# A routed expert layer: tile row and expert packed in one number, all numbers read into SyncE registers before the stage

### What does this kernel compute?

```python
# attention part
x = x + conv_ref(ln_c(x), ...)          # qkv 1x1, 5x5 depthwise, grouped 1x1, linear attention, projection, batch norm
# routed expert part
t = to_tokens(x)                        # 2048 tokens of 128
n = ln_t(t)
probs = softmax(n @ W_g)                # 8 experts
top_w, top_idx = top_k(probs, 2)
h = gelu(n @ w1[e] + b1[e])             # 128 -> 512, for every chosen expert e
y = h @ w2[e] + b2[e]                   # 512 -> 128
t = t + sum over the two chosen experts of top_w * y
x = from_tokens(t)
```

### Which lines change?

VectorE multiplies the clamped first row of each tile by 8 (`E`) and adds the tile's expert, so that `rtab` holds both; `etab` stays, for TensorE. SyncE reads the 39 numbers in five loads of up to eight ahead of the stage and keeps them all in registers; for each issue it computes row (number // 8) or expert (number % 8). Before, it read six entries of each of both tables at the start of every round of six tiles. The order of the issues and their waits are the same.

```diff
-            def load_tables(t):
-
-                held[:] = zip(*(nc.values_load_multi_w_load_instructions(
-                    tab[0:1, t:t + U], engines=[mybir.EngineType.SP], min_val=0, max_val=top,
-                    skip_runtime_bounds_check_because="the tables hold experts and rows of tiles only")[1]
-                    for tab, top in ((etab, E - 1), (rtab, DUMMY + (SPARE - 1) * P))))
-
-
-            load_tables(0)
+            for t in range(0, TILES, LOADED):
+                held.extend(nc.values_load_multi_w_load_instructions(
+                    rtab[0:1, t:min(t + LOADED, TILES)], engines=[mybir.EngineType.SP], min_val=0, max_val=(DUMMY + (SPARE - 1) * P) * E + E - 1,
+                    skip_runtime_bounds_check_because="the table holds rows of tiles and experts only")[1])
+
+            def load_rows(t):
+
+                sp.dma_start(xs[t % U], rows_d[bass.ds(held[t] // E, P), :]).then_inc(s_xl[t % U], 16)
+
+            def load_w1(t):
+
+                sp.dma_start(w1t[t % U], w1p[:, bass.ds(held[t] % E * (2 * F), 2 * F)]).then_inc(s_w1t[t % U], 16)
+
             sp.wait_ge(s_wl, 2 * E)
             sp.wait_ge(s_q1, CH)
-            for u in range(XB):
-                sp.dma_start(w1t[u], w1p[:, bass.ds(held[u][0] * (2 * F), 2 * F)]).then_inc(s_w1t[u], 16)
+            for t in range(XB):
+                load_w1(t)
             sp.wait_ge(s_fill, 16 * (E + 1))
             sp.wait_ge(s_sc, 16 * K * NT)
-            for u in range(U):
-                sp.dma_start(xs[u], rows_d[bass.ds(held[u][1], P), :]).then_inc(s_xl[u], 16)
-            for u in range(XB, U):
-                sp.dma_start(w1t[u], w1p[:, bass.ds(held[u][0] * (2 * F), 2 * F)]).then_inc(s_w1t[u], 16)
-
-            def load(t, u):
-                expert, row = held[u]
-
+            for t in range(U):
+                load_rows(t)
+            for t in range(XB, U):
+                load_w1(t)
+
+            for t in range(U, TILES):
                 sp.wait_ge(s_fT, t - U + 1)
                 sp.wait_ge(s_meta, t - U + 1)
-                sp.dma_start(xs[u], rows_d[bass.ds(row, P), :]).then_inc(s_xl[u], 16)
+                load_rows(t)
                 sp.wait_ge(s_L1, t - U + 1)
-                sp.dma_start(w1t[u], w1p[:, bass.ds(expert * (2 * F), 2 * F)]).then_inc(s_w1t[u], 16)
-
-            for t in range(U, TILES):
-                if t % U == 0:
-                    load_tables(t)
-                load(t, t % U)
+                load_w1(t)
@@ VectorE, the tables
-            v.tensor_scalar(rtab[:], tabs[:, 1], float(DUMMY + (SPARE - 1) * P), None, ALU.min).then_inc(s_tab, 1)
+            link(v.tensor_scalar(tabs[:, 1], tabs[:, 1], float(DUMMY + (SPARE - 1) * P), float(E), ALU.min, ALU.mult))
+            v.tensor_tensor(rtab[:], tabs[:, 1], tabs[:, 0], ALU.add).then_inc(s_tab, 1)
```

### What did one profiled run look like?

One profiled execution on the slowest core, in us unless ns is written; L12 is line 12 of the kernel. 1 busy time (PEld: TensorE's weight loads), 2 busy tenths in 40 slices (PEclk: granted clock), 3 DMA queues, 4 the chain that ended last, 5 costly groups with the idle time before them and its releaser, 6 DMA issues.

```text
span 267.1 us, 5828 instructions
## 1 busy us (share of the span) xinstructions
PE 198.3 (74%) x1869; PEld 173.4 (65%) x1869; DVE 188.7 (71%) x536; ACT 109.0 (41%) x241; POOL 153.6 (57%) x181
## 2 busy tenths in 40 slices
PE   0597999999969999398665050198897879889763
PEld 0344979998869999286443020097887879778562
DVE  3889979769998597987987920057786768875043
ACT  1473063603012033234897630066665657565000
POOL 3089930396989790000577777306787759776340
PEclk9999899999997999769987566559999999999757
DMA  6900058400134400000011136247686585751193
GB/s 178 363 0 1 2 199 373 158 0 4 26 132 159 158 4 0 10 2 0 31 50 52 59 99 199 63 146 227 192 277 194 188 283 180 243 180 44 60 324 116
DMA packets 22156, 33.24 MB, mean 124 GB/s; under 512 B 3400, under 2 KB 14192, under 8 KB 21344
## 3 DMA queue, kind: packets, MB, share of 16 engines
q1 hardware_dynamic: 17600, 26.10, 29.4%
q0 software_dynamic: 2272, 4.69, 5.4%
q10 hardware_dynamic: 2256, 2.10, 2.4%
HBM read 16.91 MB, written 6.73 MB: 89 GB/s over the span
## 4 chain that ended last, share of the span: by engine, by line
PE 33%; DVE 22%; SPq 16%; issue 9%; DMA 9%; POOL 6%; ACT 3%; ACTq 0%; POOLq 0%; DVEq 0%
PE ps L1058 15%; SPq L395 7%; SPq L393 5%; POOL expert_rows L450 5%; PE ps L1011 4%; DMA ar_t<-expert_rows 4%; DVE w2p L744 4%; SPq L370 4%; PE ps L1085 2%; PE ps L1299 2%; DVE ar_ln L739 2%; PE ps L1111 2%; DMA ar_ln<-in_x_tok 2%; DMA ar_qf<-rank_rows 2%; DVE ar_u L715 2%
## 5 line engine op out<-in xcount | busy, mean ns | idle before, releaser
L319 POOL TENSOR_TENSOR ar_t<-bandf,pwt 128x640 f32<-128x640 f32 (+1 forms) x48 | 53.2, 1149 | 30.2 <-PE ps L1058 18.2
L1058 PE MATMUL ps<-ar_x,ar_t 128*128 128x128 f32 (+2 forms) x480 | 58.6, 283 | 2.7 <-DVE ar_x L721 1.9
L1058 PEld LDWEIGHTS ps<-ar_x,ar_t 128*128 128x128 f32 x480 | 57.7, 200 | 4.4 <-issue 4.4
L450 POOL DMA_INDIRECT expert_rows<-ar_t,rt x32 | 31.2, 974 | 38.6 <-ACT ar_t L595 30.0
L463 POOL DMA_INDIRECT rank_rows<-ar_t x39 | 38.3, 981 | 23.2 <-ACT ar_t L488 12.1
L1011 PE MATMUL ps<-ar_ln 128*128 128x128 f16 x468 | 34.5, 226 | 0.0
L1011 PEld LDWEIGHTS ps<-ar_ln 128*128 128x128 f16 x468 | 31.2, 102 | 0.5
L1231 PE MATMUL ps<-cst,ar_t 128*128 128x128 f32 x39 | 12.3, 317 | 23.7 <-DMA ar_t<-expert_rows 23.6
L972 DVE SCALAR_TENSOR_TENSOR ar_t<-ar_t 128x512 f16<-128x512 f32 x39 | 27.0, 692 | 1.3
L964 DVE SCALAR_TENSOR_TENSOR ar_ln<-ps,ar_ln 128x128 f16<-128x128 f32 x39 | 11.1, 286 | 23.0 <-ACT ar_ln L488 21.3
L488 ACT ACTIVATE ar_kv<-ps 128x512 f32<-128x512 f32 (+1 forms) x20 | 11.2, 596 | 39.6 <-PE ps L1073 22.0
(11 more groups left out here) (136 smaller groups left out, 343.1 us busy)
## 6 DMA issues: line engine op xcount, KB each, us to landing
ar_ln<-w1p SPq DMA_DIRECT2D x39, 256.0 KB, 2.7
ar_t<-expert_rows SPq DMA_DIRECT2D x39, 65.0 KB, 2.4
wraw<-in_w SPq DMA_DIRECT2D x1, 2048.0 KB, 8.4
ar_qf<-in_w1r SPq DMA_DIRECT2D x2, 1024.0 KB, 5.3
wraw<-in_w SPq DMA_DIRECT2D x2, 1024.0 KB, 5.4
bandf<-in_band SPq DMA_DIRECT2D x3, 640.0 KB, 7.0
ar_ln<-in_x_tok SPq DMA_DIRECT2D x4, 256.0 KB, 4.4
ar_u<-in_x_ch ACTq DMA_DIRECT2D x1, 1024.0 KB, 4.7
```

The costliest lines, as they stand in the source:

```text
L319: ins = engine.tensor_tensor(out[:, o, g0:g1], band, w.unsqueeze(2).unsqueeze(3).broadcast_to(shape), ALU.mult)
L450: pool.indirect_dma_start(rows_d, bass.IndirectOffsetOnAxis(ap=posu[:, r * NT + t:r * NT + t + 1], axis=0), rr[r][:, t, :], None).then_inc ...
L1058: ins = mm_(out[:, :, y0:y1], th[h % 2][:, at:at + P], xpv[ty][:, :, g, y0 + dy:y1 + dy], start=dy == 2, stop=dy == 1)
```

### How fast was the old version?

| | |
|---|---|
| time before, median of 3 runs | 267.83 us (265.95 to 269.49) |
| profiled execution | 268.96 us, span 267.1 us |
| busy share of the span | PE 74%, PEld 65%, DVE 71%, ACT 41%, POOL 57% |
| the chain that ended last, by engine | PE 33%, DVE 22%, SPq 16%, issue 9%, DMA 9%, POOL 6% |
| of it SyncE's issues of weights (L395), rows (L393) and table loads (L370) | 7%, 5%, 4% |
| landing of a weight copy / of a tile's rows | 2.7 us / 2.4 us |

### What did the forecast say?

SyncE's table loads were taken to hold up each round's start, with TensorE's 9.5 us of waiting as the most recoverable. Taking 5 us back over 38 tiles, added work small, gave 262.8 us, range 258.8 to 266.2.

### What happened to the run time?

The edit saved 3.1% of the run time.

The changed kernel takes 259.13 us (median of 4 runs, 258.91 to 260.41) against 268.08 us of the kernel before (median of 4 runs): 9.0 us less, just inside the fast edge of the forecast range (258.8). The ratio is 0.9694, 95% interval 0.9627 to 0.9761, or 3.1% (8.2 us); it is taken over fast runs alone, and the profiled execution of the kernel before, 268.96 us, counts as a slow one. The 13 later runs of the kernel before have a median of 267.18 us, 8.1 us above the kernel after.

The account below looks back on a forecast made before the run.

Parts of the forecast that it names:

- SyncE's queue starves the stage at each round: Expert stage, between rounds of six tiles: SyncE's two table loads leave gaps of 2.3 to 3.6 us without fetches.
- the loads ahead cost nothing: Ahead of the expert stage: five loads, about 1 us each, end about 166; first row issue waits until 170.7 anyway.
- a shift and a mask are 0.1 us a tile and never bind: SyncE's issues: unpacking adds 0.1 us a tile; an issue pair, 1.27 us, stays under the other engines' pace.
- the tiles in flight hide most of the gaps: Expert stage: SyncE's gaps add up to 17 us, but tiles already fetched hide most of them.
- at most 9.5 us of TensorE's waiting can come back and 5 will: Expert stage, 179.5 to 243: TensorE waits 9.5 us; from 1.68 to 1.55-1.6 us a tile, 3 to 5 return, 5 taken.
- GpSimd, at about 1.6 us a tile, keeps a part from coming back: Expert stage: GpSimd's about 1.6 us a tile with gaps, near TensorE's 1.5, keeps some of the 9.5 us.
- The way to the other side: Preloads of 2 us delay first tiles by 2 us, GpSimd sets 1.7 us a tile: 270 us; slower given 0.04.

### Why was the prediction right in kind and small in size?

**The main cause.** The kernel became 9.0 us faster (268.08 to 259.13 us; 3.1% by the measured ratio) because SyncE no longer stops between rounds of six tiles to read two tables. With the six pairs of reads put back into the changed kernel, everything else kept, the time was 268.7 us, 1.005 of the kernel before: nothing of the gain was left. The traces show how: between rounds SyncE fetched nothing for 2.2 to 3.6 us, 17.3 us in sum, and the stage from the first row fetch to the last scatter of results took 78.3 us; without the stops it took 71.8 us, and with the reads put back 79.2 us.

**That SyncE's queue starves the stage at each round: right, and it was more than that.** The chain of waits ran through SyncE's table loads, and the kernel with the reads put back confirms it. SyncE's share of the chain fell from 16% to 1%. But SyncE was the limit between the stops too: in the kernel before it waited for no buffer in any of the 33 refills, so a round was its own issues (1.27 us a tile), its stop and a few long issues of up to 1.7 us, 10.9 us for six tiles, and each stop was pure loss to it. After the change it waited 13 times for a buffer, 4.7 us in all.

**That the loads ahead cost nothing: right, and they were cheaper than taken.** I took 1 us each and an end at 166. Four took 0.53 us and the last 1.07, over at about 162.4, while the first rows could not be fetched before 168.9, since the last scattered rows landed then. Two things are mixed in this. The reads ahead take eight numbers each, the reads in the loop took six: ahead of the stage eight numbers took 0.53 us (DMA engines busy 0.43 of the time), six took 0.75 to 0.86 (0.5 to 0.6) and seven 1.0 to 1.1 (0.19). And in the loop a read of six took 0.75 to 1.99 us, longer in every second round, also where the DMA engines were equally busy. The Trainium skill, "DMA: Bandwidth & Descriptors", section "Latency and other measured facts", gives a `tensor_load` a floor of about 600 ns; the loads of eight numbers here, 522 to 532 ns, lie a little below it, so the measurement decides, and the loads in the loop lie above it.

**That a shift and a mask are 0.1 us a tile and never bind: right.** The two register operations of a tile's issues grew from 43 and 46 ns to 85 and 87 ns, 0.08 us in sum, and SyncE has 4.7 us of waiting to spare.

**That the tiles in flight hide most of the gaps: right in amount, and only partly the reason.** Of 17.3 us of gaps 6.6 came back. With one load a round instead of two the gaps were 10.4 us, yet the stage was only 1.5 us longer than with none (261.0 us in all), where in proportion to the gaps (10.4, 17.3 and, after, about 2 us) it would have been 3.6. The fetched tiles do feed TensorE during a stop: it waited 9.5 us for rows in the stage of the kernel before, not 17.3. But what comes back is bounded by the next limit. SyncE can issue a tile in 1.27 us, and without stops the stage runs at 1.62 us a tile, GpSimd's pace; so SyncE has 6 x 0.35 = 2.1 us to spare in a round, less 0.7 us for its long issues (3.8 us over the 33 refills). A stop of up to about 1.4 us a round is then free. This is an estimate from the traces; over the six gaps it gives 7.4 us for the kernel before (measured 6.6, and 7.5 with the reads put back) and 1.4 us for one load a round (measured 1.5).

**That at most 9.5 us of TensorE's waiting can come back and 5 will: the term that was too small.** TensorE's waits for rows inside the stage fell from 9.5 to 2.3 us. Counted from the first row fetch, which was 1.95 us earlier, TensorE's last product ended 9.3 us earlier (236.4 against 247.6). The fault lies in the pace of the kernel before. It was taken as 1.68 us a tile, because I took 243 for the end of the expert work. There the last five results were still to come: results were scattered until 249.19, and from the first scatter, at 180.84, that is 1.80 us a tile. The pace after was taken as 1.55 to 1.6 and was 1.62. So the term was 68.35 - 61.71 = 6.6 us over 38 tiles, where 5 was put down. The ratio's interval is 6.4 to 10.0 us of 268, and the stage's 6.6 us is just inside it; against the kernel with the reads put back, the stage gained 7.5 us.

**The rest of the difference between the traces is not shown to be the change.** In the two profiled executions 1.95 us came off ahead of the stage, 1.6 us of it in 80 matmuls of the convolution, which took 10.81 us at a granted clock of 0.84 in one and 9.19 us at 1.00 in the other. The kernel with the reads put back had the 9.19 us too and was as slow as the kernel before; the kernel with one load a round had the 10.81 us and was fast. So this stretch did not make the gain. The Trainium skill, "TensorE: Matmul & The Clock Gate", Part 1, describes a gate that passes a part of the clock's pulses according to how busy the array was; here the granted clock was 0.50 from 26 to 28 us in the one execution and never fell in the other. What decided it stays open, and so does how much of the 9.0 us beyond the stage's 6.6 to 7.5 it holds.

**That GpSimd, at about 1.6 us a tile, keeps a part from coming back: right.** After the change GpSimd is the last to finish: its last scatter began at 240.69, 4.3 us after TensorE's last product ended; before, the distance was 1.6 us. Its own work is 1.46 us a tile (scatter 0.97, index copy 0.33, issue 0.16); the rest is waiting, before it keeps an index, until the scatter of three tiles earlier has landed. With twelve instead of six buffers for indexes and results the waits for landings (4.4 us) went, SyncE's waits for the index copy fell from 4.7 to 0.8 us, the scatters came 1.50 us apart, and the kernel took 255.0 us.

**The way to the other side did not come.** It needed loads of 2 us ahead of the stage and GpSimd at 1.7 us a tile; the loads took 0.53 to 1.07 us, and GpSimd ran at 1.62.

### What carries over to other kernels?

A register read in a queue that also issues the fetches stops all fetches for its length (2.2 to 3.6 us for two reads here). Read the numbers ahead, in a wait that is there anyway, or at least pack two tables in one. Ask first whether that queue ever waits for a free buffer: here it did not in 33 refills, which says that the queue itself set the pace. A stop costs nothing up to the time that the queue has to spare against the next limit, so halving a stop can bring most of the gain: here 5.0 of 6.6 us. Before sizing what comes back, measure the pace from the first to the last result of the engine that finishes the stage, not from a window that ends where one engine's waits end, and ask who is next: here GpSimd's loop, whose landing waits were worth another 4 us.

### What was not expected of the hardware?

- A read of eight numbers into SyncE's registers took 520 to 557 ns, a read of six in the same place 754 to 858 ns, and a read of the last seven 998 to 1073 ns, in every trace that has them. TensorE's queue shows the same step: eight numbers in 0.59 to 0.80 us, the last seven in 1.07 to 1.69. More numbers in one read are not slower. Whether the count or the place in the table makes it was not tried.
- In the stage a read of six took 0.72 to 1.99 us. The two reads from entry 6, 18 or 30 of the tables took 3.0 to 3.3 us, those from entry 12, 24 or 36 took 1.7 to 2.0; single reads went the same way: 1.77 us and 0.98 us at the same share of busy DMA engines (0.72 and 0.74).
- The same 80 matmuls took 9.19 or 10.81 us (granted clock 1.00 or 0.84) in kernels whose code up to there does the same work. That is 1.6 us, a fifth of the effect studied here.
- GpSimd's copy of 128x2 words took 0.18 us at the opening of the stage, and 0.2 to 0.65 us, mostly 0.33, later, in alternation with the scatters. What stretches it was not tried.
